# Decoder of 24 passes on one core: norm steps split, rotation table moved, entry and last norm by batch, new stage order

## What was changed

The norm's instructions become stages of their own (`norm_step`), set between other stages of VectorE. GpSimd makes the next layer's rotation table into a second buffer, while the current layer runs. The entry loads its inputs through two queues with a semaphore for each use, computes the keys and values of the cross-attention ahead of the first norm, takes the centred values straight from a product with `center_w`, and runs from the scores on batch by batch; GpSimd copies x aside. The last layernorm runs for each batch as stages of the loop, one step behind its feed-forward. All lists of stages have another order, and a table (`USES`) names the PSUM bank of every use; the four turns of o and the last weighing move from lag 2 to lag 3, and three rotations from lag 1 to lag 0.

```diff
-                if live(p):
-                    return bank, uses[j][0], uses[j][1], p
-                if back > 5:
-                    return bank, None, None, None
+        USES = [("turn_o", 0, 3, 6), ("turn", 5, 2, 0), ("turn", 6, 2, 1), ("weigh", 3, 3, 4),
+                ("turn", 7, 2, 0), ("project", 3, 1, 1), ("turn_o", 1, 3, 7), ("scores", 0, 2, 2),
+                ("project", 4, 1, 0), ("turn_o", 2, 3, 6), ("project", 5, 1, 1), ("out", 0, 3, 7),
+                ("scores", 1, 2, 2), ("turn_o", 3, 3, 6), ("project", 6, 1, 0), ("project", 7, 1, 1),
+                ("turn_probs", 0, 2, 3), ("scores", 2, 2, 2), ("center", 0, 3, 7), ("final", 0, 4, 6),
+                ("weigh", 0, 2, 4), ("project", 8, 1, 0), ("project", 9, 1, 1), ("turn_probs", 1, 2, 3),
+                ("project", 10, 1, 0), ("scores", 3, 2, 2), ("project", 11, 1, 1), ("project", 0, 0, 0),
+                ("gates", 0, 3, 6), ("turn", 0, 1, 1), ("values", 0, 3, 7), ("turn_probs", 2, 2, 3),
+                ("weigh", 1, 2, 4), ("turn", 1, 1, 0), ("project", 1, 0, 1), ("third", 0, 3, 6),
+                ("project", 2, 0, 0), ("weigh", 2, 2, 4), ("turn", 2, 1, 1), ("turn_probs", 3, 2, 3),
...
+        def bank_of(name, n):
+            return ps[[u[3] for u in USES if u[:2] == (name, n)][0]]
...
         def entry_loads(eng):
-            weights = [(w_e[i][0:h, :], a[n]) for i, (n, h) in enumerate(
-                (("wq", P), ("wk", P), ("wv", P), ("wot", P), ("xwq", P), ("xwk", DC), ("xwv", DC), ("same", P)))]
-            for dst, src in [(x_nb, a["x_nb"]), *weights[:2], (ecols[:, :], a["ecols"])]:
-                eng.dma_start(dst, src).then_inc(e_first, 16)
-            for dst, src in [*weights[2:], (vb1, a["bv"].broadcast_to([P, P])), (vb2, a["xbv"].broadcast_to([P, P])),
-                             (ctx_t[0:DC, :], a["ctx_t"]), (mean_w[:, :], a["mean_w"]), (ident[:, :], a["ident"])]:
-                eng.dma_start(dst, src).then_inc(e_load, 16)
-            for dst, src in ((identb[:, :], a["identb"]), (center_w[:, :], a["center_w"]), (mask_q[:, :, :], a["mask_q"]), (rot_base[:, :, :], a["rot_base"])):
-                eng.dma_start(dst, src).then_inc(s_const, 16)
-        E_FIRST, E_LOADS, C_LOADS = 4 * 16, 11 * 16, 4 * 16
+            load = lambda dst, src, done: eng.dma_start(dst, src).then_inc(done, 16)
+            load(half(x_nb, 0), half(a["x_nb"], 0), e_first)
+            load(w_e[WK], a["wk"], e_first)
+            load(half(x_nb, 1), half(a["x_nb"], 1), e_second)
+            load(ctx_t[0:DC, :], a["ctx_t"], e_ctx)
+            load(w_e[SAME], a["same"], e_same)
+            load(w_e[XV][0:DC, :], a["xwv"], e_xv)
+            load(vb2, a["xbv"].broadcast_to([P, P]), e_xv)
+            load(w_e[WOT], a["wot"], e_wo)
+            load(center_w[:, :], a["center_w"], e_mean)
+            load(mean_w[:, :], a["mean_w"], e_mean)
+            load(w_e[XQ], a["xwq"], e_xq)
+            load(ident[:, :], a["ident"], e_xq)
+            load(identb[:, :], a["identb"], s_const)
+            load(mask_q[:, :, :], a["mask_q"], s_const)
+            load(rot_base[:, :, :], a["rot_base"], s_const)
+
+        def entry_more_loads(eng):
+            load = lambda dst, src, done: eng.dma_start(dst, src).then_inc(done, 16)
+            load(w_e[WQ], a["wq"], e_first)
+            load(ecols[:, :], a["ecols"], e_first)
+            load(w_e[WV], a["wv"], e_wv)
+            load(vb1, a["bv"].broadcast_to([P, P]), e_wv)
+            load(w_e[XK][0:DC, :], a["xwk"], e_ctx)
+        C_LOADS = 3 * 16
...
+            for g in range(2):
+                blocks(ps[2 + g], lambda k: column(ctx_t, g, k)[0:DC, :], lambda k: w_e[XV][0:DC, :])
+            for g in range(2):
...
+                done(last)
+
             for b in range(B):
-                dve_did("xq1")
-                for j in range(2):
-                    i = 2 * b + j
-                    last = mm(ps[b][:, j * N:(j + 1) * N], q_e[:, i * P:(i + 1) * P], k_e[:, b * N:(b + 1) * N],
-                              start=True, stop=True, skip_group_check=True)
-                done(last)
...
-                    last = mm(ps[b][:, 0:N], v_e[:, i * P:(i + 1) * P], soft_t[:, b, kt * N:(kt + 1) * N],
-                              start=(kt == 0), stop=(kt == 1))
-                done(last)
...
+            entry_spread(1)
+            entry_center(2)
+            entry_weigh(3)
+            entry_variance(2)
+            entry_spread(2)
...
+            def keep_centered(b):
+                pe_did(f"mean_b{b}")
+                done(fn(of(ysq, b), ps[2 * b][:, 0:N], ACT.Square))
+                done(nc.scalar.copy(of(yc, b), ps[2 * b][:, 0:N]))
+
...
+            def entry_norm(b):
+                pe_did(f"rstd_b{b}")
+                act_did(f"yc_b{b}")
+                tt(xk[0:64, b, 0:N], of(yc, b)[0:64], ps[2 * b + 1][0:64, 0:N], ALU.mult)
+                done(tt(xk[64:P, b, 1:N + 1], of(yc, b)[64:P], ps[2 * b + 1][64:P, 0:N], ALU.mult))
...
-            for g in range(2):
-                tt(half(x_in, g), half(yc, g), ps[6 + g][:, :], ALU.mult)
+                queries(b)
+            highest(0)
+            highest(1)
+            weigh_down(0)
+            highest(2)
+            weigh_down(1)
+            add_x(0)
+            highest(3)
+            weigh_down(2)
+            entry_var(0)
+            add_x(1)
+            entry_norm(0)
+            weigh_down(3)
+            entry_var(1)
+            add_x(2)
+            entry_norm(1)
+            entry_var(2)
+            add_x(3)
+            entry_norm(2)
...
+        def rotation_table(pool, layer):
+            nc.gpsimd.tensor_tensor(rot[:, layer % 2, :, :], rot_base[:, :, :], qk_scale[:, :].unsqueeze(1).broadcast_to([P, NT, 4 * DH]),
+                                    ALU.mult).then_inc(s_rot, 1)
 
...
+            def keep_x(b):
+
+                pool.wait_ge(e_dve, E_DVE.index(f"x_b{b}") + 1)
+                if b > 0:
+                    pool.wait_ge(e_kept, 2 * b)
+                nc.gpsimd.tensor_copy(x_in[0:64, b, :], xk[0:64, b, 0:N]).then_inc(e_kept, 1)
+                pool.wait_ge(e_kept, 2 * b + 1)
+                nc.gpsimd.tensor_copy(x_in[64:P, b, :], xk[64:P, b, 1:N + 1]).then_inc(e_kept, 1)
...
-        def final_vector(dve, g):
-            tt = nc.vector.tensor_tensor
-            dve_did = lambda name: dve.wait_ge(f_dve, f_at(F_DVE, g, name))
-            pe_did = lambda name: dve.wait_ge(f_pe, f_at(F_PE, g, name))
-            dve.wait_ge(s_x2, at(1, PASSES - 4 + 2 * g + 1, 0) + 1)
...
-            tt(y3[64:P], xk[64:P, bs, 1:N + 1], x3[64:P], ALU.add).then_inc(f_dve, 1)
-            pe_did("mean")
-            dve_did("sum")
-            tt(half(yc, g), half(y, g), a[:, :], ALU.subtract).then_inc(f_dve, 1)
-            pe_did("var")
-            nc.vector.tensor_scalar(evar[:, cols4], b[:, 0:4], EPS, None, ALU.add).then_inc(f_dve, 1)
-            pe_did("rstd")
-            tt(half(y, g), half(yc, g), a[:, :], ALU.mult).then_inc(f_dve, 1)
-
...
             def next_out(s):
                 if batch(s) == B - 1 and has_next(s):
@@ -617,8 +678,13 @@
                     load(layer_of(s) + 1, "cols")
...
+            def final_center(s):
+                b = batch(s)
+                pe.wait_ge(f_sum, b + 1)
+                bank = free_bank("final", 0, s)
+                mm(bank[:, 0:N], center_w[:, :], fy[:, b, :], start=True, stop=True, skip_group_check=True).then_inc(f_center, 1)
...
             def step(i):
+                go(turn_o, i, 3, 0)
+                go(turn, i, 2, 5)
+                go(turn, i, 2, 6)
+                go(weigh, i, 3, 3)
+                go(turn, i, 2, 7)
                 go(project, i, 1, 3)
+                go(turn_o, i, 3, 1)
+                go(scores, i, 2, 0)
                 go(project, i, 1, 4)
-                go(turn_o, i, 3, 3)
-                go(scores, i, 2, 1)
+                go(turn_o, i, 3, 2)
                 go(project, i, 1, 5)
                 go(out, i, 3, 0)
+                go(scores, i, 2, 1)
+                go(turn_o, i, 3, 3)
                 go(project, i, 1, 6)
+                go(project, i, 1, 7)
                 go(out, i, 3, 1)
-                go(project, i, 1, 7)
+                go(turn_probs, i, 2, 0)
                 go(scores, i, 2, 2)
                 go(center, i, 3)
-                go(turn_probs, i, 2, 0)
+                finish(final_center, i, 4)
+                go(weigh, i, 2, 0)
                 go(project, i, 1, 8)
                 go(variance, i, 3)
+                finish(final_variance, i, 4)
+                go(project, i, 1, 9)
                 go(turn_probs, i, 2, 1)
-                go(project, i, 1, 9)
                 go(project, i, 1, 10)
                 go(spread, i, 3)
+                finish(final_spread, i, 4)
                 go(scores, i, 2, 3)
                 go(project, i, 1, 11)
-                go(weigh, i, 2, 0)
+                go(project, i, 0, 0)
+                go(gates, i, 3)
```

(209 more changed lines are left out.)

618 lines of the change are left out of this document (311 added, 307 removed).

## The program it belongs to

```python
def attn_layer(x, Wqkv, qs, ksc, Wo):
    qkv = x @ Wqkv
    q, k, v = heads(qkv)                       # 16 heads of 64
    q, k = l2norm(q) * qs, l2norm(k) * ksc
    q = q * cos * scale + rotate_half(q) * sin * scale
    k = k * cos * inv + rotate_half(k) * sin * inv
    return local_attention(q, k, v) @ Wo
def ffn_layer(x, g, bln, W1, b1, W2, b2):
    xn = (x - mu) / jnp.sqrt(var + 1e-05) * g + bln
    a, gate = jnp.split(xn @ W1 + b1, 2, -1)
    return a * gelu(gate) @ W2 + b2
...
for i in range(DEPTH):                         # 6
    x = attn_layer(shift_tokens(x), ...) + x
    x = ffn_layer(shift_tokens(x), ...) + x
...
x = _layernorm(x + _L0_attn_ref(x, ...))
x = _layernorm(x + _L0_xattn_ref(x, ctx_768, ctx_768, ...))
x = _layernorm(x + _L0_ffn_ref(x, ...))
```

## Baseline

| | us |
|---|---|
| median of 3 runs | 1005.56 |
| lowest, highest | 1005.15, 1006.6 |
| profiled execution, its time | 1007.06 |
| its span in the trace | 1005.2 |
| TensorE busy | 929.3 (92%) |
| VectorE busy | 761.9 (76%) |
| ScalarE busy | 553.5 (55%) |
| GpSimd busy | 461.9 (46%) |

### One profiled run, no edit

The page is one execution under the profiler, slowest core; times in us unless marked ns, Lnnn a source line. Parts: engine busy times, 40 slices in busy tenths (PEclk is TensorE's granted clock), DMA queues, the critical chain, the costliest instruction groups (busy, mean ns, idle before and its releaser), DMA issues.

```text
span 1005.2 us, 36326 instructions
## 1 busy us (share of the span) xinstructions
PE 929.3 (92%) x15792; PEld 654.1 (65%) x15792; DVE 761.9 (76%) x1553; ACT 553.5 (55%) x1017; POOL 461.9 (46%) x420
## 2 busy tenths in 40 slices
PE   5766799999999999999999999999999999999974
PEld 4452367667667767767767766676776776776753
DVE  4445877897897897797888789779779878878422
ACT  1213457556656646656755665665665665566540
POOL 0005466446446536535544644653653654565100
PEclk8978999999999999999999999999999999999995
DMA  6001012301202201202201211210212111111000
GB/s 202 1 0 38 2 40 56 85 10 40 61 24 67 81 2 40 78 8 76 71 24 35 66 45 45 61 40 23 62 45 63 42 40 41 44 40 39 3 1 21
DMA packets 26893, 44.19 MB, mean 44 GB/s; under 512 B 4432, under 2 KB 15248, under 8 KB 26736
## 3 DMA queue, kind: packets, MB, share of 16 engines
q1 hardware_dynamic: 26736, 41.87, 14.6%
HBM read 18.97 MB, written 0.52 MB: 19 GB/s over the span
## 4 chain that ended last, share of the span: by engine, by line
DVE 39%; PE 38%; POOL 9%; issue 7%; ACT 5%; SPq 1%; DMA 1%; DVEq 0%; POOLq 0%; ACTq 0%
DVE rope L1040 8%; PE front L699 7%; DVE ssq L1016 7%; DVE rope_b L1044 7%; PE front L692 7%; POOL rope L1183 6%; PE back L802 5%; PE weighed L750 5%; DVE negm L1074 3%; PE back L830 3%; POOL rope L1191 3%; PE back L761 3%; DVE probs L1078 2%; DVE rn_tmp L1062 2%; DVE rn_tmp L1064 2%
## 5 line engine op out<-in xcount | busy, mean ns | idle before, releaser
L1183 POOL TENSOR_TENSOR rope<-rope,rope_b 128x512 f32<-128x512 f32 x192 | 243.1, 1272 | 161.3 <-DVE rope_b L1044 161.3
L692 PE MATMUL front<-wqkv,xk 128*128 128x512 f32 x576 | 295.8, 610 | 12.1 <-DVE rope_b L1044 11.9
L1191 POOL TENSOR_TENSOR rope<-rope,rnorm 128x512 f32<-128x512 f32 x192 | 197.0, 1053 | 82.7 <-DVE rnorm L1066 78.9
L894 ACT ACTIVATE sq<-front 128x512 f32<-128x512 f32 x192 | 114.4, 596 | 199.4 <-PE front L692 199.4
L1040 DVE TENSOR_TENSOR rope<-front,rot 128x512 f32<-128x512 f32 x192 | 131.7, 686 | 42.6 <-ACT sq L894 34.2
L699 PE MATMUL front<-ident,rope 128*128 128x128 f32 x768 | 114.9, 277 | 19.5 <-POOL rope L1191 16.3
L911 ACT COPY qk_t<-front 128x512 f32<-128x512 f32 x192 | 107.8, 588 | 45.4 <-PE front L699 45.4
L692 PEld LDWEIGHTS front<-wqkv,xk 128*128 128x128 f32 x576 | 96.4, 192 | 54.1 <-issue 30.2
L1044 DVE TENSOR_TENSOR rope_b<-front,rot 128x512 f32<-128x512 f32 x192 | 130.7, 681 | 0.0
L1016 DVE TENSOR_REDUCE ssq<-sq 128x8 f32<-128x512 f32 x192 | 127.9, 677 | 0.7
L717 PEld LDWEIGHTS scores<-qk_t 64*32 64x32 f32 x6144 | 90.0, 107 | 43.5 <-issue 43.4
(11 more groups left out here) (174 smaller groups left out, 1357.4 us busy)
## 6 DMA issues: line engine op xcount, KB each, us to landing
v_late<-v SPq DMA_DIRECT2D x48, 390.0 KB, 3.7
wqkv<-in_wqkv SPq DMA_DIRECT2D x36, 256.0 KB, 2.7
v_late<-v SPq DMA_DIRECT2D x24, 130.0 KB, 3.6
wo<-in_wo SPq DMA_DIRECT2D x6, 512.0 KB, 4.0
w<-in_w SPq DMA_DIRECT2D x6, 341.0 KB, 3.0
w<-in_w SPq DMA_DIRECT2D x6, 192.0 KB, 2.5
qk_scale<-in_qk_scale SPq DMA_DIRECT2D x6, 128.0 KB, 4.6
o_t<-in_x_nb SPq DMA_DIRECT2D x1, 512.0 KB, 3.5
```

The costliest lines, as they stand in the source:

```text
L692: mm(bank[:, :], xk[:, b, t * P:(t + 1) * P], wqkv[:, c * CH:(c + 1) * CH], start=True, stop=True).then_inc(s_proj, 1)
L894: fn(sq[:, n % 4, :], PF[front_of("project", n)][:, :], ACT.Square).then_inc(s_sq, 1)
L1183: tt(ch, ch, rope_b[:, n % 4, :], ALU.add).then_inc(s_radd, 1)
L1191: tt(ch3, ch3, rnorm[:, t, c * HC:(c + 1) * HC].unsqueeze(2).broadcast_to([P, HC, DH]), ALU.mult).then_inc(s_rope, 1)
```

## Forecast, written ahead of the run

It took TensorE to bound the loop, and a chain of engines waiting for each other to bound the entry and last norm. Entry 17, end 15 and loop 3 us sum to 35 us, giving 970 us, from 950 to 988.

## Measured

The kernel now needs 3.9% less time.

The kernel after takes 965.43 us (median of 4 runs, 963.66 to 970.57), the kernel before 1005.71 us beside it; the ratio is 0.9607, with a 95% interval of 0.957 to 0.9645. The change wins 40 us. The traces differ by 43.4 us in span, 961.8 against 1005.2 us; the traced execution of after was the fastest of its four.

A forecast was written before the change was run, and what follows sets the result against it.

The forecast's parts named there:

- the entry: Start of the kernel, up to the loop: 5 us off the chain's head, 4 off its middle, 8 by overlap, 17 us.
- the end: Last layernorm: 24.3 us in two halves becomes about 9 us for the last batch, the others hidden; saves 15 us.
- the loop: TensorE-bound loop: splitting the norm and moving the table to GpSimd win at most some 14 us; 3 us counted.
- The other reading: Rival in the old-entry run: VectorE's rotations limit the loop's filling and swallow the head start; under 6 us more.
- the overlap of the batches: Entry, from the exponentials at 46.7 us to x at 72.3: overlapping batches takes 8 us off 25.6 us.
- The stretch up to the exponentials: Entry's head and middle, before 46.7 us: 5 us off by load semaphores, 4 us off the middle.
- the middle: Entry's chain: keys and values computed early and the subtraction gone take 4 us off.
- other gaps: Loop: the new order can open them, so only 3 us of some 14 us are counted.
- strongest way to the other side: Loop: TensorE waits for a bank or normalised chunk, 1.5 us more in 24 passes, 36 us, giving 1007 us.

## Review

### Why the prediction held, and which of its terms were off

The forecast was 970 us, from 950 to 988; measured were 965.4 us, against 1005.7 us before. It was a sum of three terms, 17 us for the entry, 15 for the end and 3 for the loop, and the sizes of two were off: the entry was 4 us too high, the loop 10 us too low. That 970 came within 5 us is in part luck, since these two misses go opposite ways.

**Main cause.** Some two thirds of the gain come from the two ends of the kernel, where the four batches used to go through chains of waits together, and now do so one by one. With the old entry put back alone the kernel took 978.6 us, 13.2 us more; with the old last norm put back alone it took 979.8 us, 14.4 us more. Together 27.6 of the 40.3 us. In both of these kernels the loop kept the pace of the kernel after, so the two ends and the loop can be told apart. The other 12.7 us are the loop's: its pass fell from 36.34 to 35.67 us, since TensorE stopped waiting. Each of these differences of medians is good to a few us; the traces of before and after give 12.7 us for the entry, 16.1 for the end and 14.7 for the loop.

**The end: 15 us forecast, 14.4 us measured.** The reading was that the old end is one chain over two halves, 24.3 us long, and that a norm of one batch in the loop shows what the last batch alone costs. That holds: the trace of after has 8.2 us from the last norm's sum to the end, where 9 us were worked out.

**The entry: 17 us forecast, 13.2 us measured.** The mechanism holds: the loop's first projection starts at 57.2 instead of 69.9 us, and with the old entry at 70.2. The other reading, that the filling of the loop swallows the head start, fell. The size was 4 us too large, and the term that was mis-sized is the overlap of the batches: 8 us were put down for the stretch behind the first exponential, and it shrank by 4.4 us, from 23.2 to 18.8. The stretch up to the exponentials was put at 9 us and gave 8.3, but not in the parts forecast: the loads were left 8.9 us sooner (at 4.3 instead of 13.2 us) where 5 were put down, and the middle, where 4 were put down for the early keys and values and the missing subtraction, got no shorter (33.5 us before, 34.2 after).

**The loop: 3 us forecast, 12.7 us measured. This step failed in its size.** The profile before had TensorE busy for 98.3 of 100 us, a bound of some 14 us on the gain, and the forecast took a fifth of it, on the ground that the new order could open other gaps. Between 200 and 800 us it opened none. The change won nearly all: TensorE is busy in 100.0 of 100 us in the loop after. The pace agrees with the busy share here: a pass became 1.8% shorter, and 1.7% of TensorE's time had been idle. The Trainium skill, "Perfetto Trace Analysis", section "Identifying the Most-Contended Engine", says that the busy share of matmuls is not a good measure of how close a kernel is to the roofline, and names MFU (the arithmetic done as a share of the peak rate) and the busy share of the weight loads instead. In these traces the weight loads' share moved the same way but less: 419.3 of 600 us before and 425.1 after, from 200 to 800 us, and 402.2 in the kernel with the norms in one piece.

**What in the loop won it is no single part.** The split of the norms alone, in the old order, gave 1001.5 against 1006.3 us (ratio 0.9957, interval 0.9937 to 0.9977), so 4 to 5 us. The rotation table back on VectorE, with its loads as before, cost 3 to 5 us, at the edge of what these runs resolve; its trace has 3.4 us of new waits of TensorE behind the table from 200 to 800 us. What is left of the 12.7 us, about 4 us, would be the order of the stages by subtraction, but no run showed the order alone, and the next paragraph shows that such shares do not simply add. The order is itself several moves: three turns of o (the fourth was there already), the last weighing, the first scores and three turns of queries and keys run one step later, and two rotations (the third was there already) one step earlier. None of them was tried singly.

**But the new order needs the split.** With all of the change kept and only the norm's 13 instructions back in one piece the kernel took 1008.6 us, 43 us more than with them split. As that kernel has the new ends, its loop is some 30 us slower than the loop before. The new order puts the feed-forward's gates earlier on TensorE, 3.0 us behind the product that `xn` needs instead of 4.2 us (of which 0.6 were the wait), so that `xn`, their input, becomes the last to come. In one piece the norm stands between the shifted scores and `xn` whole: `xn` starts 4.8 us after the scores instead of 2.7 us, and TensorE waits 1.5 us a pass for it. This wait is most of the 1.9 us that a pass takes longer; the other 0.4 us stay open. In the old order the gates stood behind more other work, `xn` started 3.6 us after the scores, and TensorE did not wait for it; the same piece cost at most the 0.6 us a pass of the wait for the first normalised chunk, of which the split took 0.2. The forecast's strongest way to the other side was a wait of this size, 1.5 us in each pass, to 1007 us, but for a bank or a normalised chunk. That the size fits is chance: the wait was for another input, and the forecast did not see that the split is what prevents it.

**What one undone part measures.** With the rotation table made by VectorE again, ahead of a layer's first rotation, and the new order of loads kept, the kernel took 1010.4 us, and this would have passed for a gain of 45 us by GpSimd. Its trace showed the load queue waiting 168 us for the table, and TensorE idle for 7.9 us at a layer's start and then at a granted clock of 0.50 from 345 to 350 us; with the queue's wait as in the kernel before, it took 970.2 us. Making the table a layer ahead matters here less for VectorE than because the new list of loads waits for it ahead of the projection weights.

### What to carry to other kernels

Where several independent batches go together through a chain of waits at the start or the end, price one batch's chain from the loop, where the same stages stand in the trace: the difference is the gain. Here it arrived whole, with 13.0 us of head start giving 13.2 us, in front of a loop bound by TensorE. In this pipeline by fixed lists the idle share of the busiest engine in the loop was a fair bound, 14 us, and was won nearly entirely. But order and granularity are one choice: a stage moved ahead makes its input the next limit, and the piece of 13 short instructions ahead of that input cost 43 us, ten times what the split alone was worth in the old order. When one part is undone, read the waits of the load queue too before the time is put down to that part.

### What the hardware showed that I had not expected

Some VectorE instructions from SBUF to SBUF stretch to the end of the GpSimd instruction beside them. `minus_half_ssq` of 64 columns took 0.185 us at its shortest and 1.31 us in the median of the kernel with the norms in one piece, starting 0.02 us after GpSimd's addition of 1.27 us and ending with it; in the kernel after, the instruction caught is another, at 1.21 us. It is not a matter of short ones alone: the rotation table, 512 columns from two inputs in SBUF, took 0.68 us at its shortest where VectorE made it in the new kernel with the loads of before, and 1.82 us where it started with a GpSimd addition at 324.00 us. The 512-column ones that read PSUM kept their length beside GpSimd: the lowering of the scores took 0.69 us in all its 96 executions in the kernel after. So did the sums of squares, reductions that only touch SBUF, at 0.67 to 0.69 us in all 192. The Trainium skill, "SBUF — State Buffer", section "Who interferes with whom", says that VectorE and GpSimd take one pair of SBUF ports as an exclusive lock for a whole instruction, and that a VectorE instruction contends when it has two SBUF inputs or runs in a two-port mode. The traces agree for two SBUF inputs (`rn_tmp`, 0.74 us in the kernel after, 0.23 alone) and for one PSUM and one SBUF input (the lowering). `minus_half_ssq` has one SBUF input, and would contend by that rule only in a two-port mode; no trace here shows its mode. So here a chain of short steps paid up to one GpSimd instruction where the two met, and it paid less where a read of PSUM covered part of GpSimd's time.
